# Feed-forward of one 512-token block beside the local attention of the next, with the residual held token by token

## What was changed

- The dense attention keeps its tiles, but takes x cast to bf16 by DMA into its own tile; its output projection is moved behind the fence and gives tokens on partitions.
- The residual lies token by token: three buffers of 512 tokens x 1024 features, float32, that rotate through DRAM. Layer norms use bn_stats over the free axis. Operands are turned with float32 transposes on TensorE (TH before the projections, TN after the norm), and the shift by one token is a DMA from SBUF to SBUF (XS).
- All stages behind the dense attention are one list of tasks, sorted by a position. Every engine walks that list and takes the kinds that are its own. A block's feed-forward has 65 slots of 8 or more matmuls (43 of the first product, 22 of the second); in the same 65 positions lie the turns, projections, rotary, scores, context, output projection and norm of the next block. Blocks 0 to 3 are the first layer and 4 to 7 the second.
- Local attention takes two heads of a pair in one score tile of 1024 columns (PSUM tile 2), with one exponential; turns, projections, norms and contexts share two PSUM banks (tile 3), and the feed-forward uses tiles 0 and 1.
- Weights are cast to bf16 once, DRAM to DRAM: the first layer's beside the dense attention, the second's beside the first layer's feed-forward. SyncE loads them without a cast, ten buffers deep for the feed-forward.
- The bias of a local exponential is a constant made of the largest scales; the rotation of q and k is a matmul with a permutation and the sums for the row norms a matmul with a block of ones.

```diff
+def feed_forward_slots():
+    out = []
+    for pair in range(10):
+        for kind in ("g", "a"):
+            out += [Slot(kind, 2 * pair, 0), Slot(kind, 2 * pair + 1, 0)]
+    out += [Slot("g", 20, 0), Slot("m", 21, 0), Slot("a", 20, 0)]
+    for dh in range(2):
+        out += [Slot("w", kp, dh) for kp in range(11)]
+    return out
...
+def score_tiles(b):
+    wide = [[Part(0, 0, 512)], [Part(-1, 0, 512)],
+            [Part(1, 128, 512), Part(-4, 0, 128)],
+            [Part(2, 256, 512), Part(-3, 0, 256)],
+            [Part(3, 384, 512), Part(-2, 0, 384)]]
+    if b > 0:
+        return wide
+    return [[part for part in tile if part.jj >= 0] for tile in wide if tile[0].jj >= 0]
...
+def timeline():
+    out = []
+
+    def put(at, kind, n, i=0, j=0):
+        out.append((at, len(out), Task(kind, n, i, j)))
+
+    start = -PHASE
+    for j in range(3):
+        put(start - 13, "LDS", 0, 12 + j)
+        put(start - 12, "BO3", 0, 12 + j)
+    put(start + 32, "LDS", 0, 15)
+    put(start + 32.1, "BO3", 0, 15)
+    for ch in range(16):
+        for dh in range(2):
+            g = 2 * ch + dh
+            at = start - 10 + g if ch < 4 else start + 1.6 * (g - 8)
+            put(at, "OP", 0, ch, dh)
+        put(at + 0.2, "L1S", 0, ch)
+        put(at + 0.9, "L1N", 0, ch)
+        put(at + 1.8, "L1O", 0, ch)
+    put(start - 13, "ONES", 0)
+    put(start - 11, "LIM", 0)
+    put(start + 45, "LDB", 0)
+    put(3 * PHASE + 2, "LDB", 4)
+    for n in range(8):
+        base = PHASE * (n - 1)
+        early = base - PHASE if n else base - 14
+        put(early + (22 if n else 0), "LDW", n, 0)
+        put(early + (52.5 if n else 0), "LDW", n, 1)
+        put(early + (52.6 if n else 0), "LDW", n, 2)
+        for j, at in ((3, 11.5), (4, 11.6), (5, 13.5), (6, 15.5), (7, 17.5)):
+            put(base + at, "LDW", n, j)
+        put(base - 8, "TRIG", n)
+        put(base, "COL", n)
+        for d in range(8):
+            put(base + 0.3 + d, "TH", n, d)
+        for i in range(4):
+            put(base + 8.3 + i, "V", n, i)
+        for j in range(8):
+            put(base + 12.3 + j, "QK", n, j)
+            put(base + 14.5 + j, "NR", n, j)
+            put(base + 16.2 + j, "QN", n, j)
+        tiles = len(score_tiles(n % 4))
+        for q in range(4 * tiles):
+            at = base + 18.6 + 1.3 * q * 5 / tiles
+            put(at, "S", n, q // tiles, q % tiles)
+            if q % tiles == tiles - 1:
+                put(at + 2.05, "AV", n, q // tiles, 0)
+                put(at + 2.55, "AV", n, q // tiles, 1)
+                put(at + 2.6, "CN", n, q // tiles)
+        for i in range(4):
+            for dh in range(2):
+                put(base + 48.3 + 0.5 * (2 * i + dh), "WO", n, i, dh)
+            put(base + 48.3 + i + 0.8, "XS", n, i)
+            put(base + 53.0 + 0.5 * i, "ST", n, i)
+            put(base + 55.2 + 0.4 * i, "AP", n, i)
+            put(base + 56.9 + 0.1 * i, "B2", n, i)
+        put(base + 52.3, "LR", n)
+        put(base + 55.0, "RS", n)
+        if n >= 4:
+            put(base + 57.5, "ACC", n)
+        for d in range(8):
+            put(base + 57.3 + 0.5 * d, "TN", n, d)
+    for n in range(8):
+        base = PHASE * n
+        for s, u in enumerate(FSLOTS):
+            put(base + s - 9, "LDF", n, s)
+            put(base + s, "F", n, s)
+            if u.kind in ("g", "m") and u.k % 2 == 1:
+                put(base + s + 0.95, "GE", n, u.k // 2)
+            if u.kind == "a":
+                put(base + s + 0.96, "MT", n, u.k)
+                if u.k == 20:
+                    put(base + s + 0.97, "MT", n, 21)
+            if u.kind == "w" and u.k == 10:
+                for i in range(4):
+                    put(base + s + 0.96 + 0.01 * i, "WR", n, u.dh, i)
+        after = base + PHASE
+        if n < 4:
+            put(after + 1.2, "STX", n)
+        if n < 5:
+            put(after + 20.2, "LDX", n + 3)
+        if n >= 4:
+            for i in range(4):
+                put(after + 1.4 + 0.6 * i, "FS", n, i)
+                put(after + 2.0 + 0.6 * i, "FA", n, i)
+                put(after + 2.3 + 0.6 * i, "FO", n, i)
+    for j in range(41):
+        put(2 + 4.5 * j, "PC", 1, j)
+    return [t for at, seq, t in sorted(out)]
...
+def bank_order():
+    out = []
+    for t in TIMELINE:
+        if t.kind in ("TH", "V", "QK", "AV", "WO", "TN"):
+            out.append(t)
+        elif t.kind == "NR":
+            out += [Task("N2", t.n, t.i, 0), Task("RO", t.n, t.i, 0)]
+    return out
...
-def tensor_program(k, e):
-    tensor_dense(k, e)
-    k.pass_fence(e, "tensor", "dense")
-    tensor_ln(k, e, "ln1", False)
-    for l in (0, 1):
-        k.pass_fence(e, "tensor", ("loc", l))
...
-        for grp in range(2):
...
-            tensor_local_prep(k, e, v, l, grp, "q")
-            tensor_local_prep(k, e, v, l, grp, "k")
-            tensor_local_v(k, e, v, l, grp)
...
-            tensor_attn(k, e, v, ph, local_chunks)
-        k.pass_fence(e, "tensor", ("ffn", l))
-        tensor_ln(k, e, ("il", l), True)
-        tensor_ffn(k, e, l)
-    k.pass_fence(e, "tensor", "final")
-    tensor_ln(k, e, "fl", False)
...
+def tensor_program(k, e):
+    tensor_dense(k, e)
+    k.pass_fence(e, "tensor", "dense")
+    v = local_views(k)
+    for t in TIMELINE:
+        if t.kind == "OP":
+            tensor_out(k, e, v, t)
+        elif t.kind in ("TH", "TN"):
+            tensor_turn(k, e, v, t)
+        elif t.kind == "V":
+            tensor_values(k, e, v, t)
+        elif t.kind == "QK":
+            tensor_queries(k, e, v, t)
+        elif t.kind == "NR":
+            tensor_norms(k, e, v, t)
+        elif t.kind == "S":
+            tensor_local_scores(k, e, v, t)
+        elif t.kind == "AV":
+            tensor_local_context(k, e, v, t)
+        elif t.kind == "WO":
+            tensor_local_out(k, e, v, t)
+        elif t.kind == "F":
+            u = FSLOTS[t.i]
+            if u.kind == "w":
+                tensor_ffn_out(k, e, v, t.n, t.i, u)
+            else:
+                tensor_ffn_in(k, e, v, t.n, t.i, u)
...
+def bank_free(k, e, g):
+    if g >= 2:
+        e.wait_ge(*(k.s.freed_v if BANKED[g - 2].kind in VECTOR_KINDS else k.s.freed_s).at(g - 2))
...
+def tensor_turn(k, e, v, t):
+    g = BANK_NO[t]
+    if t.kind == "TH":
+        if t.i == 0:
+            if t.n < 3:
+                e.wait_ge(*k.s.ap1.at(4 * t.n + 3))
+            else:
+                e.wait_ge(*x_ready(k, t.n).at(t.n))
+        if g == 0:
+            e.wait_ge(*k.s.ld_con.at(1))
+    elif t.i == 0:
+        e.wait_ge(*k.s.ap.at(t.n, 3))
+    bank_free(k, e, g)
+    for i in range(4):
+        if t.kind == "TH":
+            src = k.X[t.n % 3][:, i, 128 * t.i:128 * t.i + 128]
+        else:
+            src = (v.XN if t.i < 4 else v.XS)[:, i, 128 * (t.i % 4):128 * (t.i % 4) + 128]
+        mm = e.transpose(k.gbank(g)[:, 128 * i:128 * i + 128], src, k.EYE[:, :])
+    mm.then_inc(*k.s.made.tick(g))
...
+def tensor_queries(k, e, v, t):
+    g, m, side = BANK_NO[t], t.i // 2, t.i % 2
+    if side == 0:
+        e.wait_ge(*l_ring(k, t.n, 2 + m).at(t.n, 2 + m))
+    bank_free(k, e, g)
+    w = l_weights(v, t.n, 2 + m).rearrange("p (c s j) -> p c s j", c=8, s=2)
+    for c in range(8):
+        tok = 1 if c < 4 else 0
+        mm = e.matmul(k.gbank(g), w[:, c, side, :], v.HT[:, c, tok:tok + 512], start=c == 0, stop=c == 7)
+    mm.then_inc(*k.s.made.tick(g))
...
+def tensor_norms(k, e, v, t):
+    g1, g2 = number("N2", t.n, t.i), number("RO", t.n, t.i)
+    bank_free(k, e, g1)
+    e.wait_ge(*k.s.sq.at(t.n, t.i))
+    e.matmul(k.gbank(g1), k.PRM[:, 128:256], v.SQ[t.i % 2], start=True,
+             stop=True).then_inc(*k.s.made.tick(g1))
+    bank_free(k, e, g2)
+    e.wait_ge(*k.s.freed_v.at(number("QK", t.n, t.i)))
+    e.matmul(k.gbank(g2), k.PRM[:, 0:128], v.QR[t.i % 3], start=True,
+             stop=True).then_inc(*k.s.made.tick(g2))
...
+def tensor_local_scores(k, e, v, t):
+    q, b = SCORE_NO[t], t.n % 4
+    if t.j == 0:
+        e.wait_ge(*k.s.qn.at(t.n, 2 * t.i + 1))
+    if q > 0:
+        e.wait_ge(*k.s.sexp.at(q - 1))
+    for part in score_tiles(b)[t.j]:
+        key = 128 * ((4 * b + part.jj) % 8)
+        for h in range(2):
+            rows = slice(64 * h, 64 * h + 64)
+            mm = e.matmul(k.bank(2, h)[:, part.lo:part.hi], v.KR[rows, t.i, key:key + 128],
+                          v.Q[rows, t.i, part.lo:part.hi], start=True, stop=True)
+    mm.then_inc(*k.s.smade.tick(q))
...
+def tensor_local_context(k, e, v, t):
+    g, b, h = BANK_NO[t], t.n % 4, t.j
+    tiles = score_tiles(b)
+    last = len(tiles) - 1
+    bank_free(k, e, g)
+    if h == 0:
+        e.wait_ge(*k.s.smask.at(SCORE_NO[Task("S", t.n, t.i, last)]))
+        if t.n == 0 and t.i == 0:
+            e.wait_ge(*k.s.vone.at())
+    for j, tile in enumerate(tiles):
+        a = v.A[:, a_buffer(t.i, j, len(tiles)), h, :]
+        for part in tile:
+            vv = v.V[:, (4 * b + part.jj) % 8, t.i, 64 * h:64 * h + 128]
```

(229 more changed lines are left out.)

1338 lines of the change are left out of this document (519 added, 819 removed), and 6 rows, old and new, of the table DMA_SIGNALS.

## The program it belongs to

```python
x = layernorm(x + attn(x))            # dense causal attention, 16 heads of 64, scores scaled by rel_emb[min(|i-j|,16)]
x = layernorm(x + f(x))

def f(x):                             # DEPTH = 2 layers
    for l in range(2):
        x = _layer(x, ...)
    return x

def _layer(x, wqkv, qs, ksc, wo, lg, lb, w1, b1, w2, b2):
    h = shift_token(x)                # features 512..1023 come from the token before
    q, k, v = split(h @ wqkv, 3)      # 8 heads of 64
    q = l2norm(q) * qs
    k = l2norm(k) * ksc
    q, k = rotary_xpos(q, k)
    o = local_attention(q, k, v)      # softmax(8 q k^T), each query sees itself and the 512 keys before it
    x = x + o @ wo                    # 512 -> 1024
    h = shift_token(x)
    h = (h - mean) / sqrt(var + 1e-05) * lg + lb
    h = h @ w1 + b1                   # 1024 -> 2 x 2730
    a, g = split(h, 2)
    x = x + (a * gelu(g)) @ w2 + b2   # 2730 -> 1024
    return x
```

## Where the time went without the edit

| | |
|---|---|
| device time, median of 3 runs | 4270.87 us (4265.95 to 4364.85) |
| the profiled execution, slowest core | 4271.8 us |
| TensorE matmul (PE) busy | 2515.0 us, 59% |
| VectorE (DVE) busy | 1482.0 us, 35% |
| ScalarE (ACT) busy | 886.0 us, 21% |
| GpSimd (POOL) busy | 454.6 us, 11% |
| DMA | 148.07 MB, mean 35 GB/s |

### One profiled run, no edit

The page is one execution under the profiler, slowest core; times in us unless marked ns, Lnnn a source line. Parts: engine busy times, 40 slices in busy tenths (PEclk is TensorE's granted clock), DMA queues, the critical chain, the costliest instruction groups (busy, mean ns, idle before and its releaser), DMA issues.

```text
span 4271.8 us, 32074 instructions; the slowest of 8 cores (4253.2 to 4271.8 us)
## 1 busy us (share of the span) xinstructions
PE 2515.0 (59%) x10187; PEld 972.0 (23%) x10348; DVE 1482.0 (35%) x1971; ACT 886.0 (21%) x1257; POOL 454.6 (11%) x885
## 2 busy tenths in 40 slices
PE   5777778811356525551799982465435532999920
PEld 2233222200111102110344430211111101444410
DVE  3333333365422352237311115312442166111137
ACT  2555456200122202210110101122112300101000
POOL 2222221000011101110000000021001200000000
PEclk9888887756655555555899996555665566999965
DMA  4000101003100110000244431000200000444421
GB/s 100 8 8 8 15 8 20 1 40 89 30 1 1 40 40 1 1 10 1 50 75 74 78 80 30 11 1 20 50 11 1 1 10 15 75 73 76 72 85 79
DMA packets 69059, 148.07 MB, mean 35 GB/s; under 512 B 40096, under 2 KB 40224, under 8 KB 63392
## 3 DMA queue, kind: packets, MB, share of 16 engines
q0 software_dynamic: 44992, 86.07, 12.5%
q1 hardware_dynamic: 23904, 59.95, 4.4%
HBM read 206.30 MB, written 16.78 MB: 52 GB/s over the span
## 4 chain that ended last, share of the span: by engine, by line
PE 53%; DVE 21%; ACT 7%; issue 7%; DMA 6%; POOL 3%; SPq 1%; DVEq 1%; ACTq 0%; POOLq 0%; another core or an unknown queue 0%
PE PS L611 7%; PE PS L598 7%; PE PS L597 7%; PE PS L490 5%; PE PS L474 3%; PE PS L534 3%; ACT POOL L1131 3%; PE PS L380 3%; PE PS L465 3%; PE PS L432 3%; POOL POOL L1274 2%; DMA POOL<-wvP 2%; PE PS L574 2%; PE PS L408 2%; PE PS L365 1%
## 5 line engine op out<-in xcount | busy, mean ns | idle before, releaser
L598 PE MATMUL PS<-HF,POOL 128*128 128x512 bf16 (+1 forms) x1408 | 535.3, 380 | 148.6 <-DVE HF L900 145.4
L597 PE MATMUL PS<-HF,POOL 128*128 128x512 bf16 (+1 forms) x1352 | 515.9, 382 | 0.3 <-DMA POOL<-w1P 0.3
L1131 ACT ACTIVATE POOL<-PS,SMALL 128x512 bf16<-128x512 f32 x448 | 235.8, 527 | 635.0 <-PE PS L465 629.0
L1274 POOL TENSOR_TENSOR POOL<-POOL,SMB 128x128 bf16<-128x128 bf16 x448 | 191.4, 427 | 1493.4 <-ACT POOL L1131 1483.3
L474 PE MATMUL PS<-POOL 128*65 128x512 bf16 x448 | 205.0, 458 | 209.1 <-POOL POOL L1274 208.8
L611 PE MATMUL PS<-POOL 128*128 128x512 bf16 (+1 forms) x1380 | 315.1, 385 | 13.9 <-DVE POOL L1005 12.6
L1005 DVE SCALAR_TENSOR_TENSOR POOL<-PS,SMALL,RS 128x1024 bf16<-128x1024 f32 x88 | 113.0, 1284 | 511.5 <-ACT RS L1046 511.5
L559 PE MATMUL PS<-POOL,SMB 4*128 4x512 bf16 x64 | 37.1, 579 | 425.5 <-DVE RS L974 380.4
L490 PE MATMUL PS<-POOL 64*128 64x512 bf16 x512 | 220.9, 626 | 29.0 <-DVE POOL L789 29.0
L1046 ACT ACTIVATE RS<-PS,SMALL 128x1024 f32<-128x1024 f32 x88 | 98.0, 1114 | 663.6 <-PE PS L598 663.5
L768 DVE COPY RS<-PS 1x512 f32<-1x512 f32 x64 | 44.1, 689 | 524.2 <-PE PS L474 524.2
(11 more groups left out here) (173 smaller groups left out, 3159.1 us busy)
## 6 DMA issues: line engine op xcount, KB each, us to landing
POOL<-w1P POOLq DMA_DIRECT2D x88, 512.0 KB, 5.1
POOL<-w2P POOLq DMA_DIRECT2D x32, 704.0 KB, 6.5
XT<-xT SPq DMA_DIRECT2D x4, 2048.0 KB, 24.4
x1spill<-XT SPq DMA_DIRECT2D x8, 1024.0 KB, 3.9
POOL<-POOL SPq DMA_DIRECT2D x64, 128.0 KB, 2.3
RS<-x1spill SPq DMA_DIRECT2D x8, 1024.0 KB, 4.8
outT<-XT SPq DMA_DIRECT2D x8, 1024.0 KB, 3.9
POOL<-wqkvP POOLq DMA_DIRECT2D x12, 512.0 KB, 10.2
```

The lines of the kernel that those rows point to most:

```text
L597: e.matmul(pa[0:aw, cols], w[:, c, 0, 0:aw], rhs, start=c == 0, stop=c == 7)
L598: mm = e.matmul(pg[0:aw, cols], w[:, c, 1, 0:aw], rhs, start=c == 0, stop=c == 7)
L1131: e.activation(at[:, cmin:cmax], k.bank(0, ci % 2)[:, cmin:cmax], AF.Exp, bias=bias, scale=8.0).then_inc(*k.s.expd.tick(ph, q0t, hh, ci))
L1274: e.tensor_tensor(at, at, mask[kind], op=ALU.mult).then_inc(*k.s.masked.tick(ph, q0t, hh, ci))
```

## Expected

TensorE was taken to bound the merged steps: dense stage 810 + start 150 + 7 x 200 + last feed-forward 130 + tail 20 = 2,510 us, with some clock lost 2,550 us; range 2,400 to 2,800.

## Measured

The kernel now needs 42.5% less time.

| | before | after |
|---|---|---|
| device time, median | 4271.15 us (4 runs, 4265.95 to 4364.85) | 2454.4 us (4 runs, 2447.56 to 2460.17) |
| ratio | 1 | 0.5748, 95% interval 0.573 to 0.5765 |
| profiled execution, slowest core | 4271.8 us | 2458.6 us |
| TensorE matmul busy | 2515.0 us, 59% | 2020.6 us, 82% |
| VectorE busy | 1482.0 us, 35% | 938.8 us, 38% |

A forecast was written before the change was run, and what follows sets the result against it.

The forecast's parts named there:

- the start: Output projection, first norm and local block 0, without a feed-forward beside them: forecast 150 us.
- the dense stage: The dense attention at the front of the kernel, said to keep its chain: 800 us before, forecast 810 us.
- the clock would stay near full in the steps: In the seven merged steps, TensorE's clock was said to stay near full because TensorE is busy.
- the last feed-forward: The final feed-forward, which runs alone after the seven steps: forecast 130 us.
- the tail: The end of the kernel behind the last feed-forward: forecast 20 us.
- The step: One feed-forward beside one local block, seven times behind the dense attention: forecast 200 us each, TensorE the limit.
- 808 products of 0.223 us: TensorE's work in one merged step, feed-forward (520 products) and local block together: forecast 180 us.
- 20 us of waits: Added to each merged step for TensorE's waits for the two shared PSUM banks: some 20 us.
- 144 products: In a local block, scores and contexts counted as about 80 products and small float32 transposes as 64.
- The 40 us put on top for a lost clock: Allowance on the whole kernel for some clock lost, taking the sum from 2,510 to 2,550 us.
- ScalarE fits below: In a merged step, ScalarE's work of about 60 us, perhaps 90 with function table changes, fits below TensorE's 180.
- The way to the other side: Shared list makes engines wait in order, clock 0.5, feed-forward and local block add up: 4,300 us; chance of slower 0.02.

## Afterwards

### Why the prediction was right

**The direction and the size.** The prediction was 2,550 us, 2,400 to 2,800, against 4,271; measured were 2454.4 us. The reason given was that TensorE's work sets the time once the feed-forward of a block runs beside the next block's local attention and norm. In the trace TensorE is busy 172.6 of 191.0 us in the last of these steps, 90%, at granted clock 0.99. One thing was taken for granted: that the chain of a local block fits inside a step of 200 us, though the old one took 266 us per block. It did fit: the rebuilt block takes 131 us alone. What the overlap would give with the old block was not tried. The prediction also told the gain as one of overlap alone, and that is the smaller part of it.

**The main cause of the measured outcome.** Local attention and norm of 512 tokens took 266 us before (1,058 and 1,072 us per layer of four blocks), with TensorE often idle. In the changed kernel they add 76 us to a feed-forward of 115.5. Seven of eight blocks lie so: in place of 266 + 118 us each takes 190, which is 7 x 194 = 1,358 of the 1,817 us gained; output projection, first norm and local block 0 went from 469 us to 189, the last norm from 194 to a tail of 16. The gain has two parts, and a run parts them: with the same tasks, layout and buffers, but each feed-forward behind its own local block, the kernel took 2954.8 us. The new layout and the rebuilt local stage without any overlap so give 4267.8 - 2954.8 = 1,313 us, the overlapped order 500 us. The main cause is therefore the rebuilt work behind the dense attention, with 1,313 of the 1,817 us, and the overlap comes second. In that run a local block with its norm took 131 us in the mean, so 7 x (266 - 131) = 945 us come from the shorter blocks 1 to 7; some 280 us come from the start and 178 from the last norm, and feed-forwards that waited for weights took 89 back. Of the 500 us, 397 are the overlap as such and 108 are weights that a feed-forward alone asks for faster than they come (92 us of waits against 9), less 9 us by which the dense stage differed between the two traces.

**What shortened the local block is read from the trace, not shown by a run of its own.** The prediction did not price it; it only counted TensorE's work. Before, projections with their row norms and rotation took 182 us per group of heads, 91 per block, then scores, contexts and output 135 per block, then the norm 39. With the stages in a row in the new form these were 47, 72 and 21 us in the last and longest block (turns and projections 2678.9 to 2726.4 us, scores to output 2726.4 to 2798.5, norm to 2819.7). The stages of the kernel before are read from the first and last starts of its projections (L534) and scores (L465) in its trace, here the first layer's first and second group of heads:

```profile
L534 PE MATMUL PS<-HF,POOL x124: 377/379/634, 1001.5 to 1097.3; 128*128 128x512 bf16 x124
```

```profile
L534 PE MATMUL PS<-HF,POOL x124: 377/379/634, 1452.6 to 1550.6; 128*128 128x512 bf16 x124
```

The scores between them began at 1183.1 us. The count of score tiles fell from 448 for one head each to 152 for two heads; the page of the changed kernel shows the pair in one exponential:

```profile
L1225 ACT ACTIVATE M<-PS,LMX 128x1024 bf16<-128x1024 f32 (+3 forms) x152 | 158.6, 1043 | 116.3 <-PE PS L710 115.0
```

Before there were 448 of 527 ns. That the length of this chain sets the part when it stands alone was shown by a run: with the mask put into it as well, at each of 152 links, the kernel with its stages in a row took 121 us more. How much each of the other pieces (statistics over the free axis, rotation by matmul, fewer fences) gives was not tried apart.

**Is it the clock?** Not in the main. The prediction said the clock would stay near full in the steps, and it did (0.97 to 0.99). But the clock alone is not why overlap pays. In the last local block that stood alone TensorE was busy 78 of 141 us and the granted clock was 0.72 on average, between its two levels of 1.2 and 2.4 GHz; with matmuls without use added it was 0.93, and the block took 140.9 us against 140.8, the other blocks 1 to 6 us more than before. The score chain inside became shorter, 46.5 us against 51.2, and the added matmuls cost as much elsewhere, so the clock has a share of some microseconds that this run bounds from below only. The Trainium skill, "Perfetto Trace Analysis", section "Matmul Optimizations", says that the matmul engine scales its power with its utilization, so that matmuls should run back to back; the clock of these rows agrees, the time shows that it is not enough. The Trainium skill, "Perfetto Trace Analysis", section "Optimization Strategy", says of kernels whose most-contended engine changes that "performance may be improved by interleaving those regimes"; here that was worth 397 us over seven steps.

**The terms of the sum.** They were off on both sides: the dense stage, the steps, the last feed-forward and the tail together 90 us too high, the start 39 us too low. That these cancel in part is luck.
- The dense stage was forecast at 810 us and took 804.8.
- The step, 808 products of 0.223 us and 20 us of waits, was forecast at 200 us and took 190.3 in the mean (177 to 199). The count was a little high: the scores, contexts and float32 turns that I put at 144 products, 32 us, were busy 27 us, and block 4 has fewer tiles. Over seven steps that is 68 us. The 20 us of waits had the right size and in part the wrong reason: they were put down to the two shared PSUM banks, and of some 17 us in the last step 5.8 were waits for exponentials, 5.1 for VectorE's copy of a projection, which also empties its bank, and 2.3 for ScalarE's copies out of the shared banks.
- The start (output projection, first norm and local block 0) was mis-sized, 150 us forecast and 188.6 measured. Without a feed-forward beside it, local block 0 has the waits of a block alone: in the start TensorE was busy 126.8 us at clock 0.82 and waited 24 us for exponentials, 12 for the norm.
- The last feed-forward took 117.3 us (130 forecast), the tail 16 (20).
- The 40 us put on top for a lost clock were not needed, as the steps ran at 0.97 to 0.99; where the clock was lower, in the start, its loss is in the 189 us.

**ScalarE fits below.** It was forecast at 90 us of a step with the loads of function tables, and was busy 84. A run with gelu replaced by the identity, which needs no load, took 48 us less, 2406 us, though the loads are 22 us in each of seven steps, 153 us in all: only a third of them reaches TensorE, mostly through scores that wait for an exponential (33 us less). The load itself is short in this trace; timeline of ScalarE in the changed kernel:

```profile
1306.03 1.11 ACT L1225 ACTIVATE M<-PS,LMX 128x1024 bf16<-128x1024 f32 x1 [1.05 <-PE PS L710]
...
1307.16 1.28 ACT L1256 ACT_TABLE_LOAD   x1
...
1308.46 1.26 ACT L1256 ACTIVATE M<-PS,COL 128x512 f32<-128x512 f32 x2
```

It starts 0.02 us after the exponential and the gelu 0.02 us after it. The Trainium skill, "ScalarE: Activation LUTs", section "What ACT_TABLE_LOAD costs", has about 1283 ns for the load, as here, and about 1380 ns of drain on top; no such gap stands in these rows, and the measurement decides.

**The way to the other side.** The feared case was a shared list in which every wait stops every engine, at half clock, 4,300 us. Its mechanism exists and is small: a wait for the mask added before each of 152 local scores cost 65 to 70 us beside a feed-forward and 121 us with the stages in a row. So the slots of eight products between two scores hide a little under half.

**The cast of weights once in DRAM** was taken for no part of the sum. Loading them from float32 with the cast at each load, issued by GpSimd and not by SyncE, took 2510 us, 56 us more. In the trace the loads come late (44 us of waits against 9) and the norms of the blocks hold TensorE 24 us longer; which part the cast has and which the longer queue of GpSimd was not tried.

### What to carry to other kernels

Count the work of the engine that is to be the limit in the merged stage, at the rate that it shows where it is never short, and add a tenth for waits: here 180 + 20 us came within about 5% of 190. Ask separately how long the stage to be hidden is by itself: it has to fit inside the step, and a rebuilt chain can give more than the overlap, here 1,313 us against 500. Price the ends apart, since the first block has nothing beside it and still waits as a block alone (189 us where 150 were put). A low clock in a stage full of waits is mostly a sign and only in small part a cause: filling the stage up raised the clock by 0.2 and made no block shorter.

### What the runs showed of the hardware

- A local block took 140.8 us at a mean granted clock of 0.72 and 140.9 at 0.93 with filling matmuls added; a link of its chain went from 1.97 to 1.75 us, and the filling took back what that gave.
- Interleaving gelu with exponentials needed 121 loads of function tables of 1.28 us where the stages in a row needed 17.
- A float32 turn of 128x128 on TensorE took 272 to 448 ns, median 273, and eight of them in a row 1.04 us; 64 of them were 9.0 to 9.6 us of a step, where the prediction counted them as 64 products, 14 us.
- With 299 MB moved in 2,459 us in place of 148 MB in 4,272 us, and up to 179 GB/s over 200 us of a core, TensorE waited 9.4 us in all for feed-forward weights that were loaded ten buffers deep.
